# Score-bank halves lent as PSUM slots, and output weights fetched in twelve parts

**Profiler page.** How to read it: one execution, slowest core, us unless ns; L and a number is a source line. 1 busy time by engine, 2 the same in 40 slices (tenths; PEclk the granted TensorE clock), 3 DMA queues, 4 the chain that set the end, 5 groups by cost and what they waited for, 6 DMA issues and landing times.

```text
span 759.1 us, 14805 instructions
## 1 busy us (share of the span) xinstructions
PE 658.7 (87%) x5082; PEld 473.3 (62%) x5082; DVE 562.9 (74%) x1210; ACT 448.4 (59%) x1213; POOL 308.1 (41%) x395
## 2 busy tenths in 40 slices
PE   5998997998773858689899899999999999999884
PEld 4555666697332547457567567767767776787663
DVE  4677775857355787879779779988888997987633
ACT  3774452333235666775785775866867677678311
POOL 2006775500575445537437437345523732310000
PEclk9998999799997979999999999999999999999997
DMA  9210801834129333333544554665657565665600
GB/s 321 78 53 31 306 1 53 274 116 146 35 65 224 84 92 67 71 67 81 98 88 95 100 93 98 127 114 97 135 106 121 124 132 121 146 142 131 113 7 8
DMA packets 220347, 82.67 MB, mean 109 GB/s; under 512 B 197265, under 2 KB 214517, under 8 KB 220272
## 3 DMA queue, kind: packets, MB, share of 16 engines
q1 hardware_dynamic: 218352, 78.61, 44.5%
q0 software_dynamic: 768, 2.06, 0.8%
q10 hardware_dynamic: 1152, 1.05, 0.4%
HBM read 29.30 MB, written 4.19 MB: 44 GB/s over the span
## 4 chain that ended last, share of the span: by engine, by line
PE 41%; DVE 18%; issue 11%; ACT 10%; DMA 9%; POOL 6%; SPq 3%; ACTq 0%; DVEq 0%; POOLq 0%
PE psum L647 39%; DMA arena<-arena 6%; ACT arena L1170 2%; DVE arena L1611 2%; DVE arena L1620 2%; DVE arena L1669 2%; SPq L615 2%; DVE arena L1346 1%; ACT arena L1181 1%; POOL arena L1906 1%; DVE arena L1628 1%; DMA x<-in_x 1%; ACT arena L1231 1%; SPq L594 1%; ACT consts L1202 1%
## 5 line engine op out<-in xcount | busy, mean ns | idle before, releaser
L647 PE MATMUL psum<-arena 128*128 128x128 f16 (+6 forms) x4598 | 610.7, 292 | 74.4 <-ACT arena L1170 14.4
L647 PEld LDWEIGHTS psum<-arena 128*128 128x128 f16 (+2 forms) x4598 | 418.2, 122 | 236.6 <-issue 76.9
L1181 ACT ACTIVATE arena<-arena 128x128 f16<-128x128 f32 (+7 forms) x128 | 99.5, 778 | 117.2 <-DVE arena L1616 91.3
L1620 DVE SCALAR_TENSOR_TENSOR arena<-arena 128x128 f16<-128x128 f32 (+7 forms) x128 | 114.1, 892 | 40.2 <-ACT arena L1181 38.9
L1611 DVE TENSOR_REDUCE arena<-psum 128x1 f32<-128x128 f32 (+7 forms) x128 | 95.0, 742 | 18.5 <-PE psum L647 18.4
L1170 ACT ACTIVATE arena<-psum,arena 128x128 f32<-128x128 f32 (+7 forms) x128 | 94.3, 736 | 11.7 <-DVE arena L1611 11.6
L1778 POOL TENSOR_SCALAR ln_t<-ln_mv 128x1 f32<-128x1 f32 (+1 forms) x28 | 7.6, 272 | 97.9 <-DVE ln_mv L1302 96.7
L1911 POOL TENSOR_TENSOR dtb<-arena,route 128x512 f16<-128x512 f32 x21 | 24.7, 1177 | 50.0 <-ACT route L1239 50.0
L1231 ACT ACTIVATE arena<-psum 128x128 f32<-128x128 f32 x160 | 41.6, 275 | 5.3 <-PE psum L647 5.3
L1906 POOL TENSOR_TENSOR arena<-arena 128x512 f32<-128x512 f32 x24 | 38.3, 1598 | 10.2 <-DVE arena L1669 9.6
L1780 POOL TENSOR_TENSOR arena<-arena,half_neg 128x4 f32<-128x4 f32 x40 | 41.1, 1027 | 3.3
(11 more groups left out here) (194 smaller groups left out, 813.9 us busy)
## 6 DMA issues: line engine op xcount, KB each, us to landing
arena<-in_W SPq DMA_DIRECT2D x16, 352.0 KB, 7.7
arena<-in_wqkv SPq DMA_DIRECT2D x20, 256.0 KB, 2.8
arena<-arena SPq DMA_TRANSPOSE x134, 3.2
arena<-in_W SPq DMA_DIRECT2D x8, 256.0 KB, 4.0
arena<-in_wo SPq DMA_DIRECT2D x1, 2048.0 KB, 10.9
arena<-in_wmod SPq DMA_DIRECT2D x3, 512.0 KB, 5.1
arena<-in_W_in SPq DMA_DIRECT2D x1, 1156.0 KB, 9.6
x<-in_x SPq DMA_DIRECT2D x2, 512.0 KB, 5.5
```

Of the source, the lines that this page charges most:

```text
L647: return nc.tensor.matmul(out, lhsT=lhsT, rhs=rhs, start=start, stop=stop)
L1181: ac(ph[:, n % 2, 0:keys(n)], pr[:, n % 2, 0:keys(n)], ACT.Copy, scale=rinv[:, n % 4:n % 4 + 1]).then_inc(p_hi, 1)
L1620: stt(ph[:, n % 2, keys(n):2 * keys(n)], pr[:, n % 2, 0:keys(n)], rinv[:, n % 4:n % 4 + 1], ph[:, n % 2, 0:keys(n)], ALU.mult, ALU.subtrac ...
```

**Old kernel.**

- median of 3 runs: 763.05 us (761.25 to 767.74)
- the profiled execution's own time: 760.94 us
- its span: 759.1 us
- mean granted TensorE clock: 0.955
- PE (TensorE) busy: 658.7 us, 87%
- DVE (VectorE) busy: 562.9 us, 74%
- ACT (ScalarE) busy: 448.4 us, 59%
- POOL (GpSimd) busy: 308.1 us, 41%

**Reference program.**

```python
q = _rope(_layernorm(q)); k = _rope(_layernorm(k))
scores = jnp.einsum('bhqd,bhkd->bhqk', q, k) / math.sqrt(D)
scores = jnp.where(causal[None, None], scores, -jnp.inf)
attn = jax.nn.softmax(scores, axis=-1)
out = jnp.einsum('bhqk,bhkd->bhqd', attn, v)
out = out * jax.nn.sigmoid(gate)
x = x + ga * (out @ w_o.T)
...
h = jax.nn.silu(h4 @ w_gate) * (h4 @ w_up)
x = x + gb * (_sparsify_2to4(h) @ w_down)
```

**Patch.** Three edits. From step -1 to step 55, the work beside the steps turns through four banks instead of three: bank 3, the second half of S1, is the fourth (X1). Of the value products, every second group of four heads in tiles 0 to 3 goes to bank 1, the second half of S0 (X0). Before the first two heads of tile 4 write their two-bank slots, TensorE waits until X0 and X1 are drained for the last time. And the 2 MB of `wo` and the 1 MB of `wdown`, issued in five transfers before the first step, become twelve transfers of 256 KB, issued by SyncE behind the transposes of steps -1, 1, 3, ... 21; the wait for `wo` counts eight parts.

```diff
--- before.py
+++ after.py
@@ -128,6 +128,7 @@
     7: {"PE": [("shout", 7)]}, 8: {"A": [("shout", 7), ("combine", 7)]},
 }
 SPLIT_AT = range(0, 16, 2)
+OUTPUT_PARTS_AT = range(-1, 23, 2)
 
 
 BESIDE = {
@@ -214,6 +215,8 @@
 
 CENTRED = (8, 0, 1, 2, 3)
 MAIN_SLOTS = ("M0", "M1", "M2")
+WIDE_SLOTS = ("M0", "M1", "M2", "X1")
+WIDE = range(-1, 3 * HQ + 8)
 ALL_SLOTS = ("M0", "M1", "M2", "O0", "S0", "S1")
 
 
@@ -224,13 +227,14 @@
         if n is not None and live(n + S_AHEAD):
             jobs.append((("S", *head(n + S_AHEAD)), f"S{(n + S_AHEAD) % 2}"))
         for at, work in enumerate(works.get("PE", ())):
-            slots = ALL_SLOTS if n is None and at < 12 else MAIN_SLOTS
+            slots = ALL_SLOTS if n is None and at < 12 else WIDE_SLOTS if n in WIDE else MAIN_SLOTS
             if work[0] == "wo" and work[2]:
                 continue
             jobs.append((work[:2] if work[0] == "wo" else work, slots[turns % len(slots)]))
             turns += 1
         if n is not None and live(n + PV_AHEAD) and (n + PV_AHEAD) % 4 == 0:
-            jobs.append((("O", *divmod((n + PV_AHEAD) // 4, 4)), "O0"))
+            group = (n + PV_AHEAD) // 4
+            jobs.append((("O", *divmod(group, 4)), "X0" if group < 14 and group % 2 else "O0"))
     return jobs
 
 
@@ -424,7 +428,7 @@
             plan.add(job, n % 8)
         for job, slot in layer1_jobs(steps):
             plan.add(job, slot, fills=job[0] not in ("O", "wo"))
-        BANK_OF = {"S0": 0, "S1": 2, "O0": 4, "M0": 5, "M1": 6, "M2": 7}
+        BANK_OF = {"S0": 0, "X0": 1, "S1": 2, "X1": 3, "O0": 4, "M0": 5, "M1": 6, "M2": 7}
         filled = {s: sem(f"filled_{s}") for s in plan.used}
         drained = {s: sem(f"drained_{s}") for s in plan.used}
 
@@ -589,10 +593,14 @@
             def load_output_weights():
                 for n in range(2):
                     load_ffn(n)
-                sp.dma_start(wo, wo_d.rearrange("(h p) n -> p h n", p=P)).then_inc(loaded["wo"], 16)
-                for j in range(4):
-                    sp.dma_start(wdown[:, 2 * j:2 * j + 2, :],
-                                 wdown_d.rearrange("(b p j) n -> j p b n", b=2, j=4)[j]).then_inc(loaded["wffn"], 16)
+
+            def load_output_part(j):
+                if j < 8:
+                    sp.dma_start(wo[:, 2 * j:2 * j + 2, :], wo_d.rearrange("(h p) n -> p h n", p=P)[:, 2 * j:2 * j + 2, :]
+                                 ).then_inc(loaded["wo"], 16)
+                else:
+                    sp.dma_start(wdown[:, 2 * j - 16:2 * j - 14, :],
+                                 wdown_d.rearrange("(b p j) n -> j p b n", b=2, j=4)[j - 8]).then_inc(loaded["wffn"], 16)
 
             def turn_p(n):
                 i, b = n // HQ, n % 3
@@ -628,6 +636,8 @@
                         sp.dma_start(out_d[0, i * P:(i + 1) * P, :], x[:, i, :]).then_inc(stored, 16)
                 if n is None:
                     load_output_weights()
+                elif n in OUTPUT_PARTS_AT:
+                    load_output_part(OUTPUT_PARTS_AT.index(n))
             sp.wait_ge(stored, 16 * NT)
 
 
@@ -869,6 +879,9 @@
             def scores(n):
                 i, h = head(n)
                 ps = claim(("S", i, h))
+                if (i, h) in ((4, 0), (4, 1)):
+                    slot = f"X{h}"
+                    pe.wait_ge(drained[slot], plan.used[slot])
                 g = h // REP
 
                 if h == 0:
@@ -952,7 +965,7 @@
                     g = rest[0]
                     job = work[:2]
                     if i == 0 and g == 0:
-                        pe.wait_ge(loaded["wo"], 16)
+                        pe.wait_ge(loaded["wo"], 16 * 8)
                     ps = bank(job) if g else claim(job)
                     taken(pe, ("O", i, g))
                     for h in range(4 * g, 4 * g + 4):
```

**Outcome.** Run time went down by 0.77%.

| | before | after |
|---|---|---|
| median | 763.8 us (8 runs, 761.25 to 767.74) | 758.82 us (8 runs, 757.04 to 760.25) |
| ratio | 1 | 0.9923, 95% interval 0.9895 to 0.9951 |
| the profiled execution's own time | 760.94 us | 759.59 us |
| its span | 759.1 us | 757.8 us |
| mean granted TensorE clock | 0.955 | 0.950 |

A forecast was written before the change was run, and what follows sets the result against it. From about 225 to 460 us no single engine was taken to bound the kernel: TensorE and VectorE take turns, both stalling around 240 us. 4.2 + 2.2 + 5.5 - 1.5 = 10.4 us off 763.05 us gave about 753 us, range 743 to 761 us.

The forecast's parts named there:

- the stall: Around 240 us TensorE and VectorE stand still for the weight transfer; its term: about 4.2 us off the chain.
- The first transpose gets its 4.2 us back: First softmax-weights transpose, issued into the weight fetch: 7.40 us should become 3.2 us, about 4.2 us off the chain.
- The terms add up: Whole sum: 4.2 + 2.2 + 5.5 - 1.5 = 10.4 us off 763.05 us.
- The clock gives 2.2 us: 245 to 250 us: if TensorE's clock no longer falls, 5 us of work shrink to 2.8 us, 2.2 us more.
- The banks bring a quarter of the 22.3 us that TensorE waited for banks, 5.5 us: Waits for the value bank and banks beside the steps, 22.3 us in all; a quarter, 5.5 us, counted as gain.
- The twelve parts cost 1.5 us: Between transposes of tiles 0 and 1: one in six 256 KB transfers delays a transpose TensorE waits for, 1.5 us lost.
- The other side: nearly every part delays a transpose that TensorE waits for, 769 us: Tiles 0 and 1: delays of 0.8 to 1 us each, 12 us in all; freed bank waits return as VectorE waits.

**Why the prediction was right in direction and too large.**

The main cause of the measured outcome, a ratio of 0.9923: the 3 MB of output weights no longer stand in one block in front of the transposes of softmax weights, and a fourth PSUM bank for the work beside the attention takes idle time out of the tiles behind. With all weights back in one block of five transfers, behind the first two transposes, and everything else as in the change, the ratio was 1.0008 (0.9980 to 1.0037). With the weights in parts and the banks of before it was 0.9972 (0.9940 to 1.0005), with the banks and the old fetch 0.9971 (0.9942 to 0.9999). That one block costs what twelve parts don't is shown by the first of these: between the two, all else equal, lie 0.85% with intervals apart. At its old place, ahead of the first transposes, it costs less (0.9971 against 0.9923, intervals that overlap), and there the traces show it: with the banks and the old fetch the first four heads of layer 1 took 16.8 us, after the change 9.9 us. For the banks the best sign is that adding them to the parts took 4.9 us of TensorE's idle time out of heads 4 to 48, in one execution each. The gains of the halves, 0.28% and 0.29%, may simply add up to the whole: their sum lies within its interval.

The forecast was 10.4 us off 763.05 us, about 753 us, with a chance of 0.62 for over 1% faster and 0.32 for within 1%; the less likely of the two came. The time lies within the range in part by luck, since errors of two terms nearly cancel: the stall gave 2.4 us more than its term, the clock 2.2 us less than its own.

- *The first transpose gets its 4.2 us back.* Right in kind, too small: the first four heads of layer 1 took 16.5 us before and 9.9 us after, 6.6 us less, since TensorE's wait for the transpose fell from 9.2 to 0.9 us. The term left out that the block also held up SyncE, which issues it: issuing the five transfers took SyncE from 227.94 to 235.25 us, and the transpose was issued 6.8 us after the first exponential of layer 1 began, after the change 3.4 us. In four other kernels without the block ahead of the first transposes, the first four heads again took 9.9 us, and 11.0 us in a fifth. The Trainium skill, "DMA: Bandwidth & Descriptors", section "Queues, rings and completion order", says that on each DMA engine descriptors are consumed in ring order, and that all DMAs issued from SyncE share one row of rings. The trace agrees: a transpose issued behind the block took 7.40 us, and 6.69 us where the block stood behind the first two and in front of the next, against a median of 3.2 us.
- *The terms add up.* This is the step that failed: 4.2 us of transpose, 2.2 us of clock and 5.5 us of banks were summed as if what the transpose and the clock gave would stay to the end. It did not even hold for the stall. With the parts alone the 6.6 us were there at head 4, and from head 4 to head 48 TensorE stood idle 3.9 us longer than before (29.4 against 25.6 us). The same happened with the weights never fetched at all (29.0 us), so it is not the price of the parts. While TensorE stood still before, GpSimd went on: it was busy 8.99 us between heads 0 and 4 before and 6.70 us with the parts alone, and from there to head 48 72.4 us before and 74.6 us with the parts. So 2.2 us of its work come behind head 4 now. That this is what refills the idle time is an inference from these rows; no run isolated it.
- *The clock gives 2.2 us.* It gave nothing. The granted clock from head 0 to head 4 rose from 0.72 to 0.85, but from head 4 to head 48 it was 0.92 and 0.93, and TensorE's busy time over both windows 120.9 us before and 121.5 us after. Between heads 0 and 4 the lower level had mostly met a TensorE that stood idle, which costs nothing, and the 5 us of work at a granted clock of 0.56 from 245 to 250 us became 5 us of work at 0.62 from 240 to 245 us. In the profiled execution after the change the granted clock was 0.97 from head 48 to head 80, 1.00 before, and the busy time there was 2.9 us longer. The granted clock was below 1.00 in this stretch in all four kernels with the second value bank and in none of the four without it, so the banks may have cost a little there; the cause is open.
- *The banks bring a quarter of the 22.3 us that TensorE waited for banks, 5.5 us.* Too large alone, about right beside the parts: alone they took 3.1 us of idle time out of heads 4 to 48 and gained 0.29% (2.2 us); added to the parts, 4.9 us and, by the quotient of two ratios, 0.49% (3.7 us). Not a bank for all waits, though: without the second value bank the kernel had 9.2 us of waits for the gating in heads 4 to 48 and was as fast (ratio 0.9907, 0.9870 to 0.9944). With it these waits became waits for the exponential (9.3 to 11.4 us) and for transposes (3.1 to 7.9 us). And 4.8 us of the 22.3, a wait for the shared expert's bank, lay ahead of step -1, where the change adds no bank; 4.2 us of them stayed.
- *The twelve parts cost 1.5 us.* Not seen: whole change and banks without any fetch differ by 0.9 us, the parts and no fetch without the banks by 1.7 us, both inside the intervals. With the parts, TensorE's idle time over heads 0 to 80 was 0.4 us less than without any fetch in the first pair, and 1.1 us more in the second.
- *The other side: nearly every part delays a transpose that TensorE waits for, 769 us.* It did not come. What took the whole gain away was one block in the wrong place: 767.62 us, against 767.34 us for the kernel before on the same chip.

What stays open: whether the banks truly bring more once the stall is gone. Idle times lean that way (3.1 us with the stall, 4.5 and 4.9 us without), but by 1.4 and 1.8 us, about as much as the 1.6 us by which single executions of these kernels differ from head 48 to head 80. The times can't tell: with the banks and no fetch at all the ratio was 0.9911, where 0.990 or less was expected if the banks bring more without the stall and 0.992 if not, and its interval holds both. Also open are what refills heads 4 to 48 and why the granted clock fell from head 48 on with the second value bank.

**What to carry to other kernels.**

Look for bulk loads in the same queue as small transfers on the critical path: queues at 339 GB/s beside an engine at zero showed it at once, and here it helped to spread the load over the steps, and moving it as one block did not. Do not add the waits that a change removes: a wait for a buffer can be the idle time of an engine that would wait for something else next, so ask for each what ends last once it is gone. And before comparing two traces by the clock on the wall, align them on an event that the change can't have moved.

**What was not expected of the hardware.**

The first exponential of layer 1 started between 226.5 and 232.0 us in eight profiled executions, one of each kernel, though nothing before it differs in what is computed there: a spread as large as the effect under study. Kernels are told apart here by the windows between two events and by many timed runs, not by one span.

A transfer of 256 KB cost SyncE 0.57 us to issue at 240.72 us in the kernel after the change, with no block ahead of it. Behind 2 MB the four such issues took 6.84 us together, 5.32 us in the kernel with the block at step -1, so a full queue held up the issuing engine too, and with it the next transpose. SyncE's timeline before the change (start us, us, what):

```profile
227.94 0.43 SPq L592 DMA_DIRECT2D arena<-in_wo  x1
228.41 6.84 SPq L594 DMA_DIRECT2D arena<-in_wdown  x4
235.29 2.76 SPq L604 DMA_TRANSPOSE arena<-arena  x2
```

With the block in flight the queues moved 339 to 352 GB/s over 5 us; at 352 GB/s, an estimate, the 3 MB take 8.9 us wherever they stand in one block. The Trainium skill, "DMA: Bandwidth & Descriptors", section "Where 436 GB/s comes from", gives about 358 GB/s as the limit of HBM for one core and 435 GB/s as that of the fabric. The trace of the kernel before goes above the first, with 427 GB/s from 8 to 10 us in layer 0, and there stays below the second; so 358 GB/s is no ceiling here, and what held the block at 339 to 352 GB/s is open.
